# Cross-attention and routed experts: the guard of the norms moved to ACT, POOL's scatters paced one event later

**Trace summary.** How to read it: one execution, slowest core, us unless ns; L and a number is a source line. 1 busy time by engine, 2 the same in 40 slices (tenths; PEclk the granted TensorE clock), 3 DMA queues, 4 the chain that set the end, 5 groups by cost and what they waited for, 6 DMA issues and landing times. The chain is left out here.

```text
span 344.3 us, 7013 instructions
## 1 busy us (share of the span) xinstructions
PE 291.2 (85%) x2351; PEld 254.2 (74%) x2351; DVE 224.2 (65%) x897; ACT 214.9 (62%) x422; POOL 218.9 (64%) x207
## 2 busy tenths in 40 slices
PE   8899989797979899788699999896999969999400
PEld 7567767676857677576589999796998969999300
DVE  1789999989898897999866655453445514545100
ACT  3879969686786668664345667573576736676300
POOL 7033476377777777774026487786868868687781
PEclk9999899896987969899999999998799969999955
DMA  5903144251716231212621264645537464444241
GB/s 163 369 5 123 62 122 149 67 204 53 251 63 206 99 129 61 103 30 79 216 106 38 87 122 39 170 41 138 71 35 175 39 171 38 87 62 40 23 38 15
DMA packets 22819, 35.21 MB, mean 102 GB/s; under 512 B 4173, under 2 KB 14794, under 8 KB 22784
## 3 DMA queue, kind: packets, MB, share of 16 engines
q0 software_dynamic: 13280, 11.16, 20.1%
q1 hardware_dynamic: 8928, 23.27, 20.0%
q10 hardware_dynamic: 576, 0.33, 0.3%
HBM read 18.82 MB, written 16.66 MB: 103 GB/s over the span
## 5 line engine op out<-in xcount | busy, mean ns | idle before, releaser
L497 POOL DMA_INDIRECT out_dram<-y_sb,token x70 | 108.0, 1543 | 35.9 <-issue 27.2
L451 POOL DMA_INDIRECT slots_dram<-rows,place_no x90 | 88.5, 984 | 39.8 <-issue 23.4
L936 DVE SCALAR_TENSOR_TENSOR hid_lo<-ps,hid_hi 128x1024 fp32r<-128x1024 f32 x39 | 47.8, 1225 | 60.3 <-ACT hid_hi L622 60.3
L1098 PE MATMUL ps<-xgt_hi,wi_hi 128*128 128x256 f32 x160 | 52.8, 330 | 1.0 <-DVE xgt_lo L881 1.0
L1107 PE MATMUL ps<-hid_hi,wo_hi 128*128 128x256 f32 x160 | 48.7, 305 | 0.9 <-DVE hid_lo L899 0.5
L622 ACT ACTIVATE hid_hi<-ps 128x1024 fp32r<-128x1024 f32 x39 | 40.0, 1026 | 10.4 <-PE ps L1100 8.3
L1099 PE MATMUL ps<-xgt_lo,wi_hi 128*128 128x256 f32 x160 | 46.1, 288 | 0.0
L1100 PE MATMUL ps<-xgt_hi,wi_lo 128*128 128x256 f32 x160 | 46.0, 288 | 0.0
L1108 PE MATMUL ps<-hid_lo,wo_hi 128*128 128x256 f32 x160 | 45.9, 287 | 0.0
L1109 PE MATMUL ps<-hid_hi,wo_lo 128*128 128x256 f32 x160 | 45.8, 286 | 0.0
L615 ACT ACTIVATE y_sb<-ps,gate 128x128 f32<-128x128 f32 x70 | 22.0, 365 | 20.0 <-PE ps L1076 20.0
(11 more groups left out here) (138 smaller groups left out, 651.0 us busy)
## 6 DMA issues: line engine op xcount, KB each, us to landing
xg<-slots_dram SPq DMA_DIRECT2D x8, 576.0 KB, 4.1
out_dram<-rows SPq DMA_DIRECT2D x7, 576.0 KB, 3.0
x_sb<-x_dram SPq DMA_DIRECT2D x7, 512.0 KB, 3.9
ct_sb<-ctx_t_dram SPq DMA_DIRECT2D x7, 512.0 KB, 5.5
wi_sb<-w_in_dram SPq DMA_DIRECT2D x8, 256.0 KB, 4.3
wo_sb<-w_out_dram SPq DMA_DIRECT2D x8, 256.0 KB, 5.1
slots_dram<-rows,place_no POOLq DMA_INDIRECT x90, 2.3
out_dram<-y_sb,token POOLq DMA_INDIRECT x80, 3.3
```

What stands on the lines that cost most here:

```text
L451: pool.indirect_dma_start(slots[:, :], bass.IndirectOffsetOnAxis(ap=place_no[:, u % PLACES_RING, j:j + 1], axis=0), rows[:, c % ROWS_RING, ...
L497: pool.indirect_dma_start(out_parts, bass.IndirectOffsetOnAxis(ap=token[:, e, j:j + 1], axis=0), y_sb[:, e % 2, j, :], None, compute_op=AL ...
L936: dve.scalar_tensor_tensor(hid_lo[:, i % 2, :], [ps0, ps1][i % 2][:, :], 0.0, hid_hi[:, i % 2, :].bitcast(F32), ALU.max, ALU.subtract).the ...
L1098: pe.matmul(bank, w_hi, xgt_hi[:, i % 2, :], start=True, stop=False)
```

**Timings so far.**

- median of 3 runs: 346.36 us
- profiled execution, own time: 346.18 us
- its span in the trace: 344.3 us
- mean granted TensorE clock: 0.91
- busy PE / DVE / ACT / POOL: 291.2 / 224.2 / 214.9 / 218.9 us
- DVE busy in 50 to 70 us, and in 90 to 110 us: 19.69 and 18.11 of 20 us
- the 90 scatters to the slots (POOL): 88.5 us, mean 984 ns
- the 70 adding scatters of experts 1 to 7 (POOL): 108.0 us, mean 1543 ns

**Reference program.**

```python
x = x + attention(layernorm(x), ctx, ctx)        # 128 batches, 64 tokens, D = 128, 16 heads of 8
#   q, k, v = projections; k and v of each head divided by max(their norm, 1e-12)
#   out = q @ (k^T v) per head, no softmax
h = layernorm(x)                                 # 8192 tokens
weights = softmax(h @ W_router.T + b_router)     # 8 experts, the top 2 are kept
# each expert takes its first 1280 tokens: relu(rows @ w_in[e]) @ w_out[e], times the token's weight
x = x + sum over the chosen experts
```

**Change tried.** The clamp of the sums of squares from below by 1e-24 leaves DVE, and on POOL the two chunks that are summed there. ACT now does it in two activations: a rectified difference, relu(ss - 1e-24), into a tile of its own, then the root with 1e-24 as bias. A new semaphore orders the two. The ready signal moves to the instruction that sums the squares. In POOL's `keep_pace` each pair of scatters now waits for what the next pair waited for, and the last pair for the logits of chunk c + 1.

```diff
@@ POOL, sum_squares
-                order.add(pool.tensor_tensor(sums_of, twos[:, :, 0], twos[:, :, 1], ALU.add))
-                order.wait()
-                pool.tensor_scalar(sums_of, sums_of, L2_EPS * L2_EPS, None, ALU.max).then_inc(norms_ready, 1)
+                pool.tensor_tensor(sums_of, twos[:, :, 0], twos[:, :, 1], ALU.add).then_inc(norms_ready, 1)
...
+            pool.memset(least_sb[:, 0:1], -L2_EPS * L2_EPS)
+            pool.memset(least_sb[:, 1:2], L2_EPS * L2_EPS)
@@ POOL, keep_pace
                 c = sum(UNITS[u]) + 1
-                if pair == 1 and valid(c):
+                if pair == 0 and valid(c):
                     after(pool, x1_made, c)
-                if pair == 2 and valid(c + 2):
+                if pair == 1 and valid(c + 2):
                     after(pool, q_projected, c + 2)
-                if pair == 3 and valid(c + 3):
+                if pair == 2 and valid(c + 3):
                     after(pool, kv_projected, c + 3)
-                if pair == 4 and valid(c + 1):
+                if pair == 3 and valid(c + 1):
                     after(pool, attended, c + 1)
-                if pair == 5 and valid(c + 2):
+                if pair == 4 and valid(c + 2):
                     after(pool, state_summed, c + 2)
-                if pair == 6:
+                if pair == 5:
                     if valid(c + 3):
                         after(pool, q_projected, c + 3)
...
-                if pair == 7:
+                if pair == 6:
                     if valid(c + 4):
                         after(pool, kv_projected, c + 4)
...
+                if pair == 7 and valid(c + 1):
+                    after(pool, logits_ready, c + 1)
@@ ACT, the step
                     after(act, norms_ready, s)
-                    act.activation(kv_norm[:, :, :, :], ss[:, :, :, :], ACT.Sqrt).then_inc(kv_rooted, 1)
+                    act.activation(above[:, :, :, :], ss[:, :, :, :], ACT.Relu, bias=least_sb[:, 0:1]).then_inc(act_order, 1)
+                    act.wait_ge(act_order, s + 1)
+                    act.activation(kv_norm[:, :, :, :], above[:, :, :, :], ACT.Sqrt,
+                                   bias=least_sb[:, 1:2]).then_inc(kv_rooted, 1)
@@ DVE
-                order.add(dve.tensor_reduce(ss[:, :, :, :], sq[:, :, :, :].rearrange("p g a (h i) -> p g a h i", i=HD),
-                                            AX.X, ALU.add), "squares")
-
-            def guard_norms(s):
-                order.wait("squares")
-                dve.tensor_scalar(ss[:, :, :, :], ss[:, :, :, :], L2_EPS * L2_EPS, None, ALU.max).then_inc(norms_ready, 1)
+                dve.tensor_reduce(ss[:, :, :, :], sq[:, :, :, :].rearrange("p g a (h i) -> p g a h i", i=HD),
+                                  AX.X, ALU.add).then_inc(norms_ready, 1)
...
-                if valid(s) and s not in POOL_SUMS:
-                    guard_norms(s)
```

More of the change, by code:

```diff
@@ L128, in build @@
         eps_sb = sb("eps_sb", [P, 1])
+        least_sb = sb("least_sb", [P, 2])
         unused = sb("unused", [P, 1])
@@ L151, in build @@
         ss = sb("ss", [P, G, 2, HEADS])
+        above = sb("above", [P, G, 2, HEADS])
         kv_norm = sb("kv_norm", [P, G, 2, HEADS])
@@ L255, in build @@
         pool_order = sem("pool_order")
+        act_order = sem("act_order")
         weights_loaded = [sem(f"weights_loaded{b}") for b in range(2)]
```

**Effect.** New time over old: 1.010, so slower.

| | before | after |
|---|---|---|
| median | 347.03 us (26 runs) | 350.78 us (26 runs) |
| lowest to highest | 343.62 to 349.39 us | 347.28 to 353.98 us |
| profiled execution, its span | 346.18, 344.3 us | 352.56, 350.7 us |
| busy PE / DVE / ACT / POOL | 291.2 / 224.2 / 214.9 / 218.9 us | 288.4 / 222.4 / 221.7 / 219.1 us |
| last scatter to the slots starts | 158.86 us | 164.14 us |

The ratio is 1.010 (95% interval 1.0072 to 1.0128): slower by 1%. It counts only executions within 1.5% of the fastest of the same kernel, and the profiled execution of after (352.56 us) lies just beyond that. They are read for where the time goes, and the medians for how much.

A forecast was written before the change was run, and what follows sets the result against it. DVE was taken as the busiest engine up to about 150 us, then POOL's scatters lead to the slots' load. DVE's gain, mostly eaten with the slack, starts the expert stage about 0.5 us earlier: 345.8 us, range 344.0 to 347.6.

The forecast's parts named there:

- Where POOL works: POOL's scatters from 65 us on: run back to back, 1.28 us apart, so the present waits hardly bind.
- The size of the delay: Third unit's second pair of scatters, waiting for the queries' product: whole train 1.4 to 1.7 us later, net 0.7 to 1.2.
- The gain of DVE: Routing steps up to about 150 us: about 0.1 us shorter each, dense early ones more, 0.7 to 1.2 us in all.
- The slack: Between the slots' half load landing (164.8 us) and PE's turn (166.13): 1.3 us absorb most of the shift and DVE's gain.
- The expert stage: After the slots' load: starts about 0.5 us earlier and keeps its length.
- The cost on ACT: One added activation, about 0.31 us, plus a semaphore wait: root ends 0.1 to 0.4 us later, counted as nothing.
- The named other way: Pace binds at later units too: train 3 us late, expert stage about 2 us late, 348.2 us; chance of slower 0.17.

**Why the prediction was wrong.**

The prediction was 345.8 us, within 344.0 to 347.6, most likely no change. Measured were 350.78 us against 347.03, a ratio of 1.010. The three runs from which the prediction started had a median 0.7 us lower, 346.36 us; the forecast was a gain of 0.5 us, and the change was a loss of 3.75.

**The main cause is the shifted pace of POOL's scatters.** Each pair of scatters waits for what the next pair waited for. With this alone, the guard left on DVE and POOL, the kernel took 351.43 us against 347.71 (ratio 1.0109, 1.0054 to 1.0165), the whole of the loss; with the old pace and only the guard moved to ACT it took 348.14 us (1.0031, 1.0001 to 1.0061).

**Where POOL works: right.** The prediction saw that from 65 us on POOL scatters without a pause, 1.28 us apart, until the slots are loaded, so that a delay in the third unit (the scatters of chunks 2 and 3, which begin at 65 us) stays in this train of scatters to its end. A single wait added to that unit in the kernel before, which held POOL up by 4.87 us at 73 us, left the last scatter 5.37 us later and made the kernel 6.8 us slower (354.48 us). Of these 6.8 us some 2 are not explained.

**The size of the delay: the step that failed.** The prediction charged one wait, the second pair's for the queries' product, with 1.4 to 1.7 us; less what DVE would have gained until then, 0.7 to 1.2 us were left. It named the wait that sets the delay, but in the trace after, the second pair starts 3.90 us later (71.83 us instead of 67.93). These 3.90 us have three parts:

- 1.34 us lie between the pair's old start and the old end of the queries' product (69.27 us). This is the part that was charged.
- 0.79 us pass from the end of the product to the start of the waiting scatter (71.04 to 71.83 us). At most 0.36 us of the forecast can stand for this.
- 1.77 us come from the product itself, which ended at 71.04 us. It was taken at its old time. PE began that step's products 0.53 us later than before and needed 1.24 us more for them, at a granted clock of 0.60 and then 0.54 instead of 0.71 and 0.86.

The gain of DVE, which was to be taken off, had not shown by then: the instruction that writes the slots of that unit started at 64.96 us, before at 64.44. Slower scatters added another 1.4 us by the end of the train, for a reason that stays open. The first pair waits too, for the residual, and starts 3.08 us after the slots' instruction instead of 0.94. The prediction said that the shifted waits bind once and missed this one, but it costs the train nothing: that pair's scatters end at 70.28 us, before the second pair may start. With the shifted pace alone, the guard left in its old place, the same two waits were there, and the last scatter came 5.4 us later.

**The slack: right, too small for what came.** PE had about 1.3 us between the landing of the slots and their first turn, and a delay of up to 1.2 us would have gone into it. The load of the slots was issued 5.19 us later (167.82 against 162.63), and the first turn came 3.77 us later, about the 3.9 that 1.3 us of slack leave. With the guard alone on ACT the load was issued 1.25 us later, and the first turn started at 166.13 us, as before.

**The expert stage did not keep its length.** The prediction took its length as unchanged. In the trace after, 172.56 us lie between the first turn and the last output scatter, before 169.95. Of these 2.6 us 1.5 come ahead of the first output scatter, where PE's clock was granted at 0.50 instead of 1.00. The traces stand further apart than the medians, so the share of this in the 3.75 us is not known.

**The gain of DVE: right in size by the step, without effect.** A paired routing step became shorter by 0.13 us from the start of the squares' sum to that of the places (1.65 us before, 1.52 after in the typical step), about what was forecast. What the steps add up to is not shown. DVE was through with the last unit's slots at 165.46 us, before at 167.81, but in other traces at 167.10 and 164.27 us with the guard on DVE and at 164.19 and 165.24 us with it on ACT. Whatever was gained did not reach the end, as the slots' load waited for POOL. With the guard alone on ACT and the old pace the ratio was 1.0031: the train started 1.5 us later, PE waited 3.45 us for the slots, and at its clock of 0.50 after that the first output scatter came 1.08 us later, although the first turn started when it did before.

**The cost on ACT: too low by the piece, right in its effect.** The root was taken at 0.31 us and a second activation at the same. With a bias tile both take 0.40 us. The root ends 0.24 us later, counted from the start of the squares' sum in a routing step (2.07 against 1.83 us), within the 0.1 to 0.4 us of the forecast. That DVE takes the norms only after masking the state, so that this costs nothing, was right too: in the step after the one at 100 us DVE scales the keys 2.56 us after the start of the sum, before 2.57. Only in the first step do the norms reach DVE 0.4 us later, of which 0.14 us was there ahead of the guard. In the Trainium skill, "ScalarE: Activation LUTs", section "What ACT_TABLE_LOAD costs", each pointer operand of an activation adds about 93 ns. The trace agrees: 309 ns without a bias, 402 with one. The same page of the Trainium skill, section "Table sets: the hidden batching unit", says that relu is in every table set. The trace agrees here too, with 18 table loads before and 18 after.

**The named other way was nearest.** It had a train 3 us late and a time of 348.2 us, by waits that bind in later units. The train was late by more, and by the third unit alone; the later units found POOL already behind, and there every pause in the train stayed at 0.30 or 0.31 us.

Not settled is what PE's clock cost. After the wait for the slots it was granted at 0.50 (1.2 GHz) and products took 0.42 us instead of 0.28. With PE kept busy by idle products through the wait the clock stayed at 1.00 and the first output scatter came 3.15 us earlier (177.51 against 180.66), 2.37 of them after the first turn. But the kernel took 351.21 us all the same, an interval of about 1.8 us to each side.

**What to carry to other kernels.**

An engine that runs a queue of equal pieces without a pause, and whose last piece opens the next stage, is on the path from the start of that queue, however far ahead of the stage it lies. Here a wait at 73 us was felt at 164. Before shifting a wait in such a queue, compare each wait with the time at which the piece would start by itself, at the point where the queue has no backlog yet; further on a backlog hides the same waits. Count the delay from releaser to start, and do not add two waits of which the later hides the earlier. The queue also takes over every change in the releaser's own time: here the queries' product came 1.77 us later, and the train with it. Work taken off another engine, even the busiest, then moved only the wait for the queue in this kernel.

**What the runs showed of the hardware that was not expected.**

- A scatter that had waited for another engine started about 0.8 us after that engine's instruction ended (0.84 and 0.79 us in the changed kernel, 0.77 for the slots in the kernel before), against 0.30 us between scatters that need not wait.
- The same step does not get the same clock in every trace. Ahead of the router's products PE waited 2.1 to 2.3 us in all six, and from 64 to 66 us its clock was granted at 0.50 in four of them, at 0.69 in one and at 1.00 in one.
- After a wait of 6 us PE was granted 0.50 of its clock, and products that took 0.28 us took 0.42; kept busy with idle products through the same wait, it was granted 1.00. After a wait of 3.45 us, with the guard alone on ACT, it was granted 0.50 too.
- A first output scatter that came 3 us earlier, with PE kept busy in the wait, was made up for by the fourth expert: the waits for the adding scatters of the second and third expert to land grew from 2.5 to 4.1 and 3.9 us in that trace.
